# Unused full-width products in front of the first scores and behind each score of two units

## What was changed

Five products of 128 rows and 512 columns, whose result nobody reads, are put into TensorE's order ahead of the first score, behind the last wait for the biases and projections. One more stands behind each of the 16 steps of units 0 and 1, 32 in all. They read the high parts of two weights (float32r) and write bank `shifted[1]`, which nothing else uses between the projections of sequence 0 and the first shifted product. Each adds one to a new semaphore, and TensorE waits for all 37 ahead of the first shifted product.

```diff
+        unused_ok = sem("unused_ok")
...
@@ def shifted_matmul(i, g, t, u):
                 if t == 3 and not live(i, B):
                     wait(pe, max_ok, TILES * UNITS)
+                if t == 0 and isinstance(u, int) and u == 0:
+                    pe.wait_ge(unused_ok, AHEAD + TILES * LAG)
                 if live(i, B):
                     wait(pe, exp_ok, TILES * u + t + 1 - shifted_age(slot, t))
...
+            AHEAD = 5
+
+            def unused_products(count):
+
+                for _ in range(count):
+                    pe.matmul(shifted[1][:, :].rearrange("p (c d) -> p c d", c=C), wqkv["q"][0][:, 0, 0:P],
+                              wqkv["k"][0][:, :, :], start=True, stop=True).then_inc(unused_ok, 1)
+
             def batch(i):
                 for g in range(steps(i)):
                     s = UB * i + g
...
                             if not score and live(s - LAG, UNITS):
                                 shifted_matmul(i, g, t, s - LAG)
+                        if isinstance(i, int) and i == 0 and g < LAG:
+                            unused_products(1)
 
                         if isinstance(i, int) and i == 0:
                             if (g, t) == (0, 4):
...
+            unused_products(AHEAD)
             over_batches(pe, batch)
```

## The computation

```python
def _L0_cond_ref(x, t_emb, ln1_w, ..., b2):
    ...
    xn = _layernorm(x, ln1_w, ln1_b)
    t_attn = t_emb @ wt_attn + bt_attn
    shift_a, scale_a = jnp.split(t_attn, 2, axis=-1)
    xn = _modulate(xn, shift_a, scale_a)
    q = (xn @ wq + bq).reshape(B, S, H, hd).transpose(0, 2, 1, 3)
    k = (xn @ wk + bk).reshape(B, S, H, hd).transpose(0, 2, 1, 3)
    v = (xn @ wv + bv).reshape(B, S, H, hd).transpose(0, 2, 1, 3)
    scores = jnp.einsum('bhqd,bhkd->bhqk', q, k) / math.sqrt(hd)
    attn = jax.nn.softmax(scores, axis=-1)
    out = jnp.einsum('bhqk,bhkd->bhqd', attn, v)
    out = out.transpose(0, 2, 1, 3).reshape(B, S, D)
    x = residual + (out @ wo + bo)
    ...
    h = jax.nn.gelu(xn @ w1 + b1, approximate=False)
    x = residual + (h @ w2 + b2)
    return x
```

## The kernel as it stood

| | |
|---|---|
| median of 3 runs | 713.3 us (712.89 to 713.62) |
| profiled execution's own time | 713.03 us |
| its span in the trace | 711.2 us |
| mean granted TensorE clock | 0.976 of full speed |
| TensorE busy | 685.9 us (96%) |
| VectorE busy | 480.6 us (68%) |
| ScalarE busy | 448.5 us (63%) |
| GpSimd busy | 276.4 us (39%) |

### Its profile

One profiled execution on the slowest core, in us unless ns is written; L12 is line 12 of the kernel. 1 busy time (PEld: TensorE's weight loads), 2 busy tenths in 40 slices (PEclk: granted clock), 3 DMA queues, 4 the chain that ended last, 5 costly groups with the idle time before them and its releaser, 6 DMA issues.

```text
span 711.2 us, 13953 instructions
## 1 busy us (share of the span) xinstructions
PE 685.9 (96%) x4269; PEld 414.5 (58%) x4269; DVE 480.6 (68%) x902; ACT 448.5 (63%) x857; POOL 276.4 (39%) x247
## 2 busy tenths in 40 slices
PE   8899999999999999999999999999999999999997
PEld 7644354444444444445444444433388999999996
DVE  4487978888888797887888878787234355535410
ACT  3325777677768767777776877776854554455442
POOL 6582072052225207306213421300065466655653
PEclk9857999999999999999999999999999999999999
DMA  5745321222112221222212221110000000000001
GB/s 194 197 89 190 83 55 47 53 60 67 47 45 58 65 57 45 48 64 57 56 45 49 67 64 47 46 47 3 1 1 1 30 31 29 0 29 29 29 0 60
DMA packets 25144, 38.94 MB, mean 55 GB/s; under 512 B 6646, under 2 KB 10012, under 8 KB 25116
## 3 DMA queue, kind: packets, MB, share of 16 engines
q1 hardware_dynamic: 22812, 32.55, 18.0%
q10 hardware_dynamic: 2304, 6.03, 2.3%
HBM read 8.67 MB, written 4.19 MB: 18 GB/s over the span
## 4 chain that ended last, share of the span: by engine, by line
PE 80%; DVE 12%; issue 5%; ACT 1%; POOL 1%; SPq 1%; DVEq 0%; DMA 0%; POOLq 0%; ACTq 0%
PE work L974 13%; PE pv L1041 13%; PE scores L974 13%; PE shifted L1077 12%; PE scores L1059 9%; DVE neg_max L872 8%; PE shifted L1284 6%; PE pv L1284 3%; PE scores L1284 3%; PE work L1030 2%; PE scores L987 1%; PE work L992 1%; DVE stats L724 1%; DVE resid L762 1%; PE work L1013 1%
## 5 line engine op out<-in xcount | busy, mean ns | idle before, releaser
L872 DVE TENSOR_REDUCE neg_max<-scores 128x1 f32<-128x512 f32 x512 | 328.2, 682 | 84.5 <-PE scores L1059 82.3
L607 ACT ACTIVATE probs<-shifted 128x512 f32<-128x512 f32 x504 | 279.6, 599 | 77.6 <-PE shifted L1077 75.0
L1059 PE MATMUL scores<-k_stack,q_stack 48*128 48x512 f32 x512 | 201.9, 475 | 13.1 <-DVE neg_max L872 11.2
L1077 PE MATMUL shifted<-q_stack,k_stack 50*128 50x512 f32 x504 | 195.3, 459 | 0.1
L1077 PEld LDWEIGHTS shifted<-q_stack,k_stack 50*128 50x128 f32 x504 | 80.8, 186 | 126.3 <-ACT probs L607 106.1
L1041 PE MATMUL pv<-probs,v_ones 128*32 128x512 f32 x1024 | 137.3, 608 | 0.3 <-ACT probs L607 0.2
L502 POOL TENSOR_TENSOR q_stack<-probs,q_stack 128x512 fp32r<-128x512 f32 x64 | 82.8, 1298 | 102.8 <-ACT probs L701 97.7
L1059 PEld LDWEIGHTS scores<-k_stack,q_stack 48*128 48x128 f32 x512 | 82.7, 192 | 36.3 <-DVE neg_max L872 32.0
L698 ACT ACTIVATE q_stack<-scores,b_now 128x512 fp32r<-128x512 f32 x64 | 44.1, 690 | 86.8 <-PE scores L974 86.8
L367 POOL TENSOR_TENSOR rstd<-mean_var,eps 128x4 f32<-128x4 f32 x16 | 3.2, 201 | 168.6 <-DVE mean_var L730 168.6
L739 DVE TENSOR_SCALAR xhat<-resid,mean_var,rstd 128x256 f32 (+1 forms) x36 | 36.6, 1079 | 25.0 <-POOL rstd L369 25.0
(11 more groups left out here) (202 smaller groups left out, 1133.6 us busy)
## 6 DMA issues: line engine op xcount, KB each, us to landing
q_stack<-q_hi SPq DMA_DIRECT2D x128, 64.0 KB, 2.2
k_stack<-k_hi SPq DMA_DIRECT2D x124, 64.0 KB, 2.2
q_stack<-q_lo SPq DMA_DIRECT2D x64, 64.0 KB, 2.2
k_stack<-k_lo SPq DMA_DIRECT2D x64, 64.0 KB, 2.2
out_dram<-resid ACTq DMA_DIRECT2D x8, 512.0 KB, 2.6
resid<-in_x_dram SPq DMA_DIRECT2D x1, 3072.0 KB, 10.2
probs<-in_L_cond_w_dram SPq DMA_DIRECT2D x2, 1024.0 KB, 7.2
resid<-in_x_dram ACTq DMA_DIRECT2D x1, 512.0 KB, 3.6
```

The lines of the kernel that those rows point to most:

```text
L607: act.activation(probs[:, kt % 2, h, :], bank[:, :], ACT.Exp, scale=float(HD) ** -0.5).then_inc(exp_ok, 1)
L872: dve.tensor_reduce(neg_max[:, g % 2, col:col + 1], score_bank(g, t)[:, :], AX.X, ALU.max, negate=True).then_inc(max_ok, 1)
L1059: pe.matmul(score_bank(g, t)[:, :], q_stack[rows, g, pair, P * qt:P * qt + P], k_stack[rows, g, pair, :], start=True, stop=True).then_inc( ...
L1077: pe.matmul(shifted_bank(i, slot, t)[:, :], k_stack[rows, slot, pair, P * kt:P * kt + P], q_stack[rows, slot, pair, :], start=True, stop=T ...
```

## On the chip

The edit cost 3.0% of the run time.

| | before | after |
|---|---|---|
| median | 713.1 us (4 runs, 712.56 to 713.62) | 734.41 us (4 runs, 733.98 to 734.63) |
| ratio | | 1.0298, 95% interval 1.028 to 1.0316 |
| span of the profiled execution | 711.2 us | 732.1 us |
| mean granted TensorE clock | 0.976 | 0.965 |
| TensorE busy | 685.9 us | 710.3 us |

Between the first score and the first shifted product lie units 0 and 1, and the whole loss: 26.9 us before, 49.2 us after, 22.3 us more. The first score starts 0.1 us earlier, and behind the two units 1.3 us come back, which leaves the 20.9 us between the spans.

The account below looks back on a forecast made before the run. The prediction took TensorE's clock, at 1.2 GHz for 34 us through units 0, 1 and half of unit 2, as the bound; savings of 6.3 us less 0.2 us delay, some 6 us, gave 707.2 us, range 705.3 to 711.0.

Parts of the forecast that it names:

- That the unused products would be free behind the scores: Units 0 and 1: the 32 cost nothing at full clock; score plus unused product 0.46 us, under a maximum's 0.61 us.
- The sum: Unit 0 from 15.5 to about 12 us, unit 1 12.6 to about 11.8, unit 2 about 2 less: some 6 us.
- That the clock would stay full: Units 0 and 1: TensorE, working about three quarters of the time, mostly on 128 rows, keeps its full clock.
- The strongest way to the other side: Clock falls at 29 us anyway; 32 products at 0.43 us add 13.8 us; about 720.5 us; chance of slower 0.09.
- That the five in front would fill the gap: Before the first score: five products fill 1.15 us, the wait for the stacks, delaying that score 0.1 to 0.2 us.
- That what follows is one chain: Behind these units: other feeds end early enough and one chain follows, so the some 6 us gain should reach the end.

## Review

### Why the prediction was wrong

The forecast was 707.2 us, faster; the kernel took 734.41 us in place of 713.1 us. Point by point:

- **That the unused products would be free behind the scores.** This step failed, and it is the main cause of the loss. The prediction took 0.23 us for a 512-column product, the spacing in a row of 128-row products, and 0.46 us for a score and an unused product, less than the 0.61 us of a maximum. The pair takes 0.86 us at 2.4 GHz and 1.45 us at 1.2 GHz. Each change between a 48-row score and a 128-row product costs as much as a weight load that nothing hides, 0.20 us at full clock (0.43 less 0.23) and 0.29 us at half (0.72 less 0.43), and each unused product makes two such changes. With the same 32 products of the same size put four behind every fourth score, 48 changes fewer, the kernel took 726.05 us, 8.4 us less; with them on 48 rows, in the half that the score leaves free, 712.13 us; with the 32 left out and the five in front kept 711.62 us (ratio to before 0.9989, interval 0.9973 to 1.0005). The run on 48 rows takes away the changes and also lets the unused product stream beside the score (a pair took 0.43 us at 1.2 GHz), so it shows the whole price of the 128 rows and not that of the changes alone. That the 0.20 and 0.29 us are the load is read from the load's own 0.19 and 0.29 us and from the next load beginning only behind the stream; an emptying of the engine within that time would not be seen apart from it. The Trainium skill states in "TensorEngine Tiling (Array Packing)", section Tiling Modes, that a change of tiling mode, as opposed to a change of tile, drains the engine. The traces agree: 0.72 us between starts with the change of row count, 0.43 us without, at the same clock.
- **The sum.** From the first score of one unit to that of the next, unit 0 took 23.9 us and unit 1 25.1 us (15.0 and 11.9 us before), where about 12 and 11.8 us were forecast; unit 2 took 15.0 us in place of 16.3 us. Between the first score and the first shifted product the chain that ended last had before 10.8 us of scores, 8.3 us of maxima, 7.4 us of modulation, value-bias products and transposes, and 0.3 us of gaps. After, it had 21.7 us of unused products, 21.9 us of scores, 5.6 us of the others and no maxima. So 21.7 us of unused products and 11.1 us more for the scores came in, and 8.3 + 1.8 + 0.3 us went: 22.4 us, where 22.3 us are measured. Of the 43.6 us of scores and unused products, 10 x 0.20 + 54 x 0.29 = 17.7 us are exposed loads. The term that was put at nothing is that: the 21.7 us of the unused products, and what they do to the scores beside them.
- **That the clock would stay full.** It failed too. The unused products were to keep it full through both units; it fell about 3 us later than before, at about 32 us, and came back at about 83.4 us in place of 63.3 us. In all that time TensorE shows no idle time. Its busy records hold the exposed loads as well as the streams (of 1.45 us of a pair 0.86 us are streams); whether that is why the clock stayed low was not settled. With twelve more unused products laid among the modulation and value-bias products the clock lasted until 38.9 us and then fell amid the pairs. The late return is mostly a result: both kernels regain the clock 7 to 10 us into unit 2, when shifted products, value sums and projections stand close together, and unit 2 itself came 22 us later. Nor would a full clock have saved the forecast: at 2.4 GHz the 32 pairs alone would take 32 x 0.86 = 27.5 us, an estimate from ten such pairs, and the two units with all that lies between the scores took 26.9 us before.
- **The strongest way to the other side.** The prediction named the clock's fall in spite of the products, with 720.5 us. That was the right side, and undersized by 14 us, because it again took the bare stream, 0.43 us at half clock, for a product that costs two exposed loads besides, 0.43 + 2 x 0.29 = 1.01 us.
- **That the five in front would fill the gap.** This held. They took 1.26 us, ended as the stacks landed, and the first score started at 26.87 us in place of 26.97 us. With the five alone, one profiled execution took 709.95 us: the clock lasted past the modulation products, which took 1.95 us in place of 3.58 us. Five of ten runs lay there (709.95 to 710.50 us) and five at 712.73 to 713.74 us, within 0.1 us of the range of before, so over all ten the difference is not clear of zero. A gain of some 2.5 us in half of the executions is what is left of the 6 us that were forecast.
- **That what follows is one chain.** It held, but for 1.3 us that unit 2 gave back: the loss of units 0 and 1 reached the end nearly whole.

### What to carry to other kernels

Take the price of a product from a row with the same neighbours: a row of like products hides its weight loads, and a lone 128-row product between two 48-row ones pays both. If unused products are to keep TensorE at work beside row-tiled ones, give them the rows that the tiled product leaves free, or put them together in one group. Look for such a change of row count in the trace of before, where one already stood (0.20 us at 2.4 GHz). And check that the products do hold the clock before counting what it would give back: a busy share of 100% did not go with the full clock here.

### What the runs showed of the hardware

- A 48-row product and a 128-row product next to each other start 0.43 us apart at 2.4 GHz and 0.72 us at 1.2 GHz, with 512 columns, where each has the other kind on both sides; two 128-row products in a row 0.23 and 0.43 us.
- Two 48-row products on different halves of the rows start together, and the next two can start 0.43 us later at 1.2 GHz (49.93 and 50.36 us, with the unused products on 48 rows), also where a half gets new weights each time.
- The granted clock fell to 1.2 GHz and stayed there for 51 us while TensorE's busy time was 100%, in the kernel with scores and 128-row products by turns.
